# Self attentions with fourfold spread keys, 64-row score tiles and block-diagonal values

**Trace summary.** How to read it: one execution, slowest core, us unless ns; L and a number is a source line. 1 busy time by engine, 2 the same in 40 slices (tenths; PEclk the granted TensorE clock), 3 DMA queues, 4 the chain that set the end, 5 groups by cost and what they waited for, 6 DMA issues and landing times. The chain is left out here.

```text
span 1977.7 us, 54076 instructions
## 1 busy us (share of the span) xinstructions
PE 1669.1 (84%) x22251; PEld 1421.5 (72%) x22251; DVE 956.9 (48%) x2107; ACT 748.9 (38%) x1700; POOL 447.1 (23%) x627
## 2 busy tenths in 40 slices
PE   6999845789997899886899969997698988878895
PEld 5888645669995778664788758984577966666784
DVE  5665373241115888635412167765656744434413
ACT  3555372124332555432133336652224322333222
POOL 3443102012212444110244322210102200010241
PEclk9999855679998999876899989998898979676898
DMA  4111000049882211001599843321001163000596
GB/s 140 51 52 30 5 0 3 4 178 335 327 304 100 61 46 51 6 3 66 176 312 315 267 165 95 94 79 46 4 26 37 39 228 98 4 1 4 174 309 213
DMA packets 82024, 220.01 MB, mean 111 GB/s; under 512 B 19160, under 2 KB 35032, under 8 KB 74656
## 3 DMA queue, kind: packets, MB, share of 16 engines
q1 hardware_dynamic: 69888, 191.11, 29.4%
q0 software_dynamic: 8160, 22.29, 3.0%
q10 hardware_dynamic: 3776, 3.67, 0.6%
HBM read 201.62 MB, written 15.34 MB: 110 GB/s over the span
## 5 line engine op out<-in xcount | busy, mean ns | idle before, releaser
L2325 PEld LDWEIGHTS ps<-xt,w 128*128 128x128 f32 x1728 | 202.1, 192 | 38.6 <-issue 28.6
L2325 PE MATMUL ps<-xt,w 128*128 128x128 f32 x1728 | 211.1, 277 | 19.3 <-DMA w<-in_L_ffn_w 14.6
L2378 ACT ACTIVATE g<-ps,b 128x128 f32<-128x128 f32 x340 | 125.0, 368 | 244.8 <-PE ps L2325 223.0
L2335 PE MATMUL ps<-w,g 128*128 128x256 f32 x864 | 201.0, 380 | 0.0
L2335 PEld LDWEIGHTS ps<-w,g 128*128 128x128 f32 x864 | 157.5, 190 | 18.6 <-ACT g L2378 0.4
L2414 POOL DMA_INDIRECT x<-rows,token x85 | 83.1, 978 | 262.5 <-DVEq L2514 237.6
L2419 POOL DMA_INDIRECT results<-y,dest x85 | 83.6, 984 | 256.0 <-DVE y L2547 256.0
L2539 DVE COPY xt<-ps 128x256 f32<-128x256 f32 x85 | 36.1, 424 | 196.4 <-PE ps L2315 196.4
L2547 DVE COPY y<-ps 128x256 f32<-128x256 f32 x85 | 36.1, 425 | 161.7 <-PE ps L2335 161.7
L767 PE MATMUL ps<-c,w 128*128 128x258 f32 x512 | 95.3, 298 | 7.4 <-DVE pt L1078 5.6
L777 PE MATMUL ps<-w,c 128*128 128x256 f32 x512 | 90.6, 290 | 0.5 <-issue 0.5
(11 more groups left out here) (449 smaller groups left out, 3760.4 us busy)
## 6 DMA issues: line engine op xcount, KB each, us to landing
w<-in_L_ffn_w SPq DMA_DIRECT2D x124, 512.0 KB, 5.0
w<-in_L_ffn_w SPq DMA_DIRECT2D x46, 1024.0 KB, 5.1
c<-in_ctx SPq DMA_DIRECT2D x96, 258.0 KB, 2.8
rows<-in_w_L_xattn SPq DMA_DIRECT2D x32, 192.0 KB, 2.5
rows<-in_w_L_xattn SPq DMA_DIRECT2D x8, 768.0 KB
c<-in_w_L_xattn SPq DMA_DIRECT2D x8, 514.0 KB
raw<-in_L_ffn_w SPq DMA_DIRECT2D x16, 256.0 KB, 2.7
tails<-in_w_L_xattn SPq DMA_DIRECT2D x5, 768.0 KB, 7.6
```

What stands on the lines that cost most here:

```text
L2325: mm = nc.tensor.matmul(hidden_bank(par, h), b.w1[:, par, c, h * P:(h + 1) * P], b.xt[:, par, c, :], start=c == 0, stop=c == DC - 1)
L2335: mm = nc.tensor.matmul(k.ps[:, YB + par, 0:D], b.g[:, par, h, :], b.w2[:, par, h, :], start=h == 0, stop=h == HC - 1)
L2378: nc.scalar.activation(b.g[:, par, h, :], hidden_bank(par, h), func, bias=b.b1[:, par, h:h + 1]).then_inc(s.g_ready, 1)
```

**Starting point.**

- median of three runs: 1973.27 us (1969.93 to 1978.62)
- profiled execution, own time: 1979.57 us
- its span: 1977.7 us, mean granted TensorE clock 0.876
- PE, PEld busy: 84%, 72%
- DVE, ACT, POOL busy: 48%, 38%, 23%
- value products (line 1519), all four stages: PE 59.8 us busy, 24.5 us idle before them

**Reference program.**

```python
q = jnp.einsum('bld,dhe->blhe', x, Wq)          # k and v alike
a = jnp.einsum('bqhd,bkhd->bhqk', q, k) / Dh ** 0.5
a = jnp.where(mask, a, NEG_INF)                 # L0_attn and L3_attn
a = jax.nn.softmax(a, axis=-1)
o = jnp.einsum('bhqk,bkhd->bqhd', a, v)
return jnp.einsum('blhe,hed->bld', o, Wout)
```

**Modification.** The keys are spread instead of the queries, in four copies, each zeroed but for one head of four, so that 64 rows of channels give the scores of four heads: 16 matmuls a tile and set, of 128 columns. Queries are then on partitions for all heads alike; a score tile takes two banks, and banks, scores and probabilities are doubled. The values go into a buffer `vx` that GpSimd clears, and DMAs write four heads' values onto its diagonal blocks; a value product has 128 rows, 68 columns and four heads, and there are 16 a tile. Scores are made two tiles ahead. The columns of the value weights are permuted on the host (`fourths`). In the attentions with one set, ScalarE spreads two of the four copies and GpSimd the others (VectorE for the first tile); in `L0_attn`, each of the three engines spreads one set.

```diff
+def clear_diagonal(k, v, vx, cleared):
+    k.nc.gpsimd.memset(v[:, :, :, 16:17], 1.0).then_inc(cleared, 1)
+    for half in range(2):
+        k.nc.gpsimd.memset(vx[:, half * 4:(half + 1) * 4].rearrange("p i b e g d -> p (i b e g d)"), 0.0).then_inc(cleared, 1)
+
+def spread_values(k, sp, v, vx, half):
+    tiles = slice(half * 4, (half + 1) * 4)
+    for b_ in range(BT):
+        for e in range(4):
+            sp.dma_start(vx[e * S:(e + 1) * S, tiles, b_, e].rearrange("p i g d -> p i (g d)"),
+                         v[b_ * S:(b_ + 1) * S, tiles, 4 * e:4 * e + 4, :].rearrange("p i g d -> p i (g d)")).then_inc(
+                             k.values_spread[half], 16)
...
 def prepare(...)
             load_early(k, sp, s, early, ahead)
+            if diagonal is not None:
+                sp.wait_ge(s.diagonal_cleared, 2)
+                for q in range(2):
+                    sp.wait_ge(*taken(len(units) - 2 + q, 0))
+                spread_values(k, sp, *diagonal, 0)
...
+            if diagonal is not None:
+                clear_diagonal(k, *diagonal, s.diagonal_cleared)
...
 def self_attention(...)
+        @block.sync
+        def _(sp):
+            if len(sets) == 1:
+                spread_values(k, sp, v, vx, 1)
...
                 if causal:
-                    for r in range(4):
+                    for r in range(2):
                         rows = slice(r * S, (r + 1) * S)
-                        for c in range(DC):
-                            nc.tensor.matmul(k.ps[c * 64:(c + 1) * 64, SB + r, 0:P], k.same[rows, :],
-                                             spread(k.causal[rows, :], BT, 1), start=True, stop=False, skip_group_check=True)
-                for b_ in range(BT):
-                    for m, (_, keys) in enumerate(sets):
-                        for r in range(4):
-                            rows = slice(r * S, (r + 1) * S)
-                            for c in range(DC):
+                        nc.tensor.matmul(k.ps[:, at + r, 0:DC * P], k.causal[rows, :], spread(k.ident[rows, rows], DC * 4, 1),
+                                         start=True, stop=False, skip_group_check=True)
+                for m, (queries, _) in enumerate(sets):
+                    for c in range(DC):
+                        for r in range(2):
+                            rows = slice(r * 64, (r + 1) * 64)
+                            for b_ in range(BT):
                                 own = i * P + b_ * S
-                                last = nc.tensor.matmul(k.ps[c * 64:(c + 1) * 64, SB + r, b_ * S:(b_ + 1) * S],
-                                                        b.qx[rows, i % 2, m, c, b_, :, :], keys[rows, c, own:own + S],
+                                last = nc.tensor.matmul(k.ps[b_ * S:(b_ + 1) * S, at + r, c * P:(c + 1) * P],
+                                                        queries[rows, c, own:own + S],
+                                                        kx[rows, i % 2, m, c, :, b_ * S:(b_ + 1) * S],
...
             def probs_values(i):
+                if i == 0:
+                    pe.wait_ge(k.values_spread[0], first_half)
+                if i == 4:
+                    pe.wait_ge(k.values_spread[1], second_half)
                 pe.wait_ge(s.turned_ready, i + 1)
-                for h in range(16):
-                    for b_ in range(BT):
-                        rows = slice(b_ * S, (b_ + 1) * S)
-                        last = nc.tensor.matmul(k.ps[rows, PB, h * 17:(h + 1) * 17], b.pt[rows, h % 8 // 2, h // 8, h % 2, :],
-                                                v[rows, i, h, :], start=True, stop=True)
+                for r in range(2):
+                    for c in range(DC):
+                        g = 2 * c + r
+                        for b_ in range(BT):
+                            last = nc.tensor.matmul(k.ps[b_ * S:(b_ + 1) * S, PB, g * 68:(g + 1) * 68],
+                                                    b.pt[:, 2 * r + c, b_ * S:(b_ + 1) * S], vx[:, i, b_, :, g, :],
+                                                    start=True, stop=True)
...
             scores(0)
+            scores(1)
             for i in range(NT):
                 turn_probs(i)
-                if i + 1 < NT:
-                    scores(i + 1)
+                if i + 2 < NT:
+                    scores(i + 2)
...
 def phase_features(...)
+        @block.gpsimd
+        def _(pool):
+            clear_diagonal(k, *diagonal, s.diagonal_cleared)
+
+        @block.sync
+        def _(sp):
+            for half in range(2):
+                sp.wait_ge(s.diagonal_cleared, half + 2)
+                spread_values(k, sp, *diagonal, half)
```

More of the change, by code:

```diff
@@ L56, in constants @@
     out["seq4"] = (p[:, None] // S == np.arange(BT)[None, :]).astype(f)
-    out["causal"] = np.where(np.arange(S)[None, :] <= (p % S)[:, None], 0.0, NEG).astype(f)
+    out["causal"] = np.where((p % S)[:, None] <= (p % S)[None, :], 0.0, NEG).astype(f)
     out["first"] = (p[:, None] == (p[None, :] // S) * S).astype(f)
@@ L63, in constants @@
     out["half2"] = (p[:, None] // 16 % 2 == np.arange(2)[None, :]).astype(f)
-    out["same"] = (p[:, None] % S == np.arange(2 * S)[None, :] % S).astype(f)
+    out["quarter4"] = (p[:, None] // 16 % 4 == np.arange(4)[None, :]).astype(f)
     out["tail4"] = ((p[:, None] < 2 * BT) & (p[:, None] % BT == np.arange(BT)[None, :])).astype(f)
@@ L120, in wo_rows, with fourths @@
     return np.concatenate([w, np.zeros((P - ng * hd,) + w.shape[1:], w.dtype)]) if ng * hd < P else w
+def fourths(w):
+    return w.reshape(-1, 4, 4, 16).transpose(0, 2, 1, 3).reshape(w.shape)
 def conv_blocks(w):
@@ L152, in packs @@
     lam = np.repeat(g("lambda_raw"), 16)
-    out["L0_attn"] = [("wq", chunks(g("Wq"))), ("wk", chunks(g("Wk"))), ("wv", chunks(g("Wv"))),
+    out["L0_attn"] = [("wq", chunks(g("Wq"))), ("wk", chunks(g("Wk"))), ("wv", chunks(fourths(g("Wv")))),
                       ("wqp", chunks(g("Wqp"))), ("wkp", chunks(g("Wkp"))), ("wo", chunks(g("Wo"))),
@@ L169, in packs @@
     out["L3_attn"] = [("wq", chunks(g("Wq").reshape(D, D))), ("wk", chunks(g("Wk").reshape(D, D))),
-                      ("wv", chunks(g("Wv").reshape(D, D))), ("wo", chunks(g("Wout").reshape(D, D)))]
+                      ("wv", chunks(fourths(g("Wv").reshape(D, D)))), ("wo", chunks(g("Wout").reshape(D, D)))]
     g = lambda k: i[f"L3_ffn_{k}"]
@@ L174, in heads @@
         return np.repeat(w.reshape(-1, 4, 16), 4, axis=1).reshape(-1, D)
-    out["L3_gqa"] = [("wq", chunks(g("qw"))), ("wk", chunks(heads(g("kw")))), ("wv", chunks(heads(g("vw")))),
+    out["L3_gqa"] = [("wq", chunks(g("qw"))), ("wk", chunks(heads(g("kw")))), ("wv", chunks(fourths(heads(g("vw"))))),
                      ("wo", chunks(g("ow"))), ("bq", column(g("qb"))), ("bk", column(heads(g("kb")).reshape(-1))),
-                     ("bv", row(heads(g("vb")).reshape(-1))), ("bo", row(g("ob"))),
+                     ("bv", row(fourths(heads(g("vb")).reshape(1, -1)))), ("bo", row(g("ob"))),
                      ("gamma", row(g("norm1_w"))), ("gamma2", row(g("norm2_w")))]
@@ L342, in load_early @@
         sp.wait_ge(s.early_loaded, 16 * len(early))
+def clear_diagonal(k, v, vx, cleared):
[9 more added lines that the diff above has]
+                             k.values_spread[half], 16)
 def prepare(k, src, z, ht=None, padded=None, jobs=(), token_major=(), gain=None, shift=None, w_at=None,
-            early=(), clear_early=None, fold=None, ahead=(), known=False, once=False, logits=None):
+            early=(), clear_early=None, fold=None, ahead=(), known=False, once=False, logits=None, diagonal=None):
     nc = k.nc
@@ L1458, in _, with self_attention @@
             settle(NT - 1)
-def self_attention(k, w, qt, kt, v, into, causal=False, relu=False, scale=0.25, more=(), after=None):
+def self_attention(k, w, sets, kx, v, vx, into, causal=False, relu=False, scale=0.25, after=None):
     nc = k.nc
-    sets = [(qt, kt), *more]
     SB, TB, PB, OB, YB = 0, 4, 5, 6, 7
@@ L1467, in self_attention, with spreader, spreads, spread_due @@
     names = ("spread_act spread_dve spread_pool scores_done max_ready shifted probs_ready turned_done turned_ready pv_done "
-             "sums_ready rsum_ready o_ready ot_done ot_ready y_done y_added y_biased ones_set noted settled x_shifted scaled rooted "
+             "sums_ready rsum_ready o_ready ot_done ot_ready y_done y_added y_biased noted settled x_shifted scaled rooted "
              "inverted x_added z_ready z_turned")
+    def spreader(i, m, e):
+        if len(sets) == 1:
+            return "act" if e < 2 else "dve" if i == 0 else "pool"
+        if i == 0 and m == 2 and e < 2:
+            return "dve"
+        return ("act", "dve", "pool")[m]
+    def spreads(engine, i):
+        return [(m, e) for m in range(len(sets)) for e in range(4) if spreader(i, m, e) == engine]
+    def spread_due(engine, i):
+        return sum(len(spreads(engine, j)) for j in range(i + 1))
```

(136 more changed lines are left out.)

7 lines of the change are left out of this document (3 added, 4 removed).

**Predicted.** The prediction took TensorE to set the pace where the change acts. Its sum: 1973.3 - 29 (values) - 7 (one-set scores) - 14 (three-set stage) + 9 (costs) = 1932 us, range 1908 to 1960.

**Effect.** Faster: a run takes 4.2% less time than it did.

The changed kernel takes 1888.81 us (median of four runs, 1885.24 to 1889.39) against 1971.6 us (four runs): a ratio of 0.9583, 95% interval 0.9557 to 0.9609.

The account below looks back on a forecast made before the run.

Parts of the forecast that it names:

- TensorE sets the pace: Where the change acts, TensorE is the limit; value products 17.0 us busy plus 7.3 idle, then 14.2 plus 7.3.
- Value products: Attention tiles: 64 small matmuls become 16, busy and idle 2.7 us to about 1.0; credited 0.9 a tile, 29 us.
- Scores: Score products, 32 a set to 16: 7 us over 24 one-set tiles, 14 us in the three-set stage.
- The terms were added: Whole kernel: gains of 29, 7 and 14 us and costs of 9 us were simply summed to 1932 us.
- Lookahead adds little: Attention loops: scoring two tiles ahead gains little, as waits for probabilities are short; no us credited.
- Costs of 9 us: Clearing, spreading the values and a longer start: 3 us charged in each of three stages.
- up to 11.7 us for clearing a half: GpSimd clears two halves of the diagonal buffer, up to 11.7 us each, hidden under projections in part.
- The rival: Clearing and spreading delay the first value product 20 us in each of three stages, about 1983 us; slower given 0.07.

**Why the prediction missed the size.**

The prediction forecast 1932 us, a gain of 41 us; the kernel took 1888.8 us, a gain of 83. The direction was right and the main mechanism was named only in part.

The main cause of the measured outcome is the number of TensorE's instructions. Before the change the attentions' loops of eight tiles ran at the pace at which TensorE got its instructions. They come over a DMA queue in packets of 16 KB, about 255 matmul and weight load records each, and one came in 3.7 to 4.3 us in each of the four loops. With the products cut back to the old number and everything else of the change kept, the kernel took 1974.9 us, a ratio to before of 0.9993 (0.9966 to 1.002). And doubling the streamed columns of the scores cost that kernel 0.9 us, but the changed one 21.4 us: with many instructions the array waits for them, with few its own work counts.

*TensorE sets the pace, and idle time named "issue" beside the value products is what the change removes.* The engine was right; that the pauses mark a pace for the whole loop was not seen. In the kernel before, one pause of 2.15 us began as an instruction packet started, and all 26 such pauses over 0.7 us ended 2.27 to 2.90 us after a packet's start. All idle time in "issue" makes only 36.5 of the 214.6 us of the four loops, but the loops shrank by 91.9 us.

*Value products: 2.7 us a tile of busy and idle time, about 1.0 us after, credited with only 0.9 us of the difference because of overlap; 29 us.* This is the step that failed. With the value products alone cut in four the kernel lost 45.3 us, and with the scores already cut the same cut lost 63.6 us (1911.3 to 1974.9); the difference without a discount, 1.7 us a tile, would have been 54 us. The likely reason is that time under a supply limit is not shared with neighbours, whose instructions wait in the same stream. The price after was near: 5.9 us busy for 256 records of eight tiles, 0.74 us a tile.

*Scores: 0.3 us a tile in three attentions, 1.7 us in the one whose scores sum three products (the three-set attention); 21 us.* With score products alone cut in two the kernel lost 22.5 us. The sum held by luck: the one-set tiles lost about 0.1 us each and the three-set tiles 2.9.

*The terms were added.* This failed too, as they do not add: 45.3 and 22.5 us make 67.8, both cuts together lost 86.1. While either part alone is small, the loops have some slack against the supply. Of the 42 us between the forecast and the measured gain, about 18 are this, 16 the value term, 6 the costs and 1.5 the scores.

*Lookahead adds little.* It held: with scores one tile ahead the kernel took 1882.7 us, an interval of ratios that overlaps that of the change.

*Costs of 9 us, and up to 11.7 us for clearing a half.* The kernel with both cuts, which pays all of these costs, is 3 us above the kernel before. Clearing took 3.7 us a half and in the second attention ended 10 us before GpSimd's next work; outside the loops the changed program grew by 1.7 us (90.2 us less in the span, 91.9 us less in the loops). The rival, in which clearing and spreading hold up the attentions by 20 us each, did not come. Smaller waits are there: in the second attention after, GpSimd adds the bias, 4.5 us, before it spreads the third tile's keys, and TensorE stood idle for 4.1 us at that tile's scores; the fourth attention's loop has a wait of the same length for spread keys.

How the sum could have been made from the rows: a tile of the three-set attention had 346 matmul records and as many weight loads, 692 instructions or 2.7 packets, and at one packet in 4.05 us (all four loops together: 214.6 us, 53 packets) this makes 11.0 us, where 11.5 was measured. A one-set tile without a mask has 202 records, 1.58 packets, 6.4 us against 6.2 to 6.5; with a mask 218 records and 6.9 us against 6.4. The pace is taken from the same loops, so this shows that one pace fits all four, not more. After the change 142 and 74 records make 4.5 and 2.4 us, less than the periods of 6.1 and 3.7, so that other limits take over.

The granted clock (the mean over a loop, as a share of full speed) rose from 0.55-0.69 to 0.83-0.92, and the output products, whose code is unchanged, went from a mean of 606 to 405 ns in the second attention. That accompanies the gain rather than making it. In three kernels with nearly the same number of instructions a packet took 4.05 us over the four loops at a mean clock of 0.61 (before), 4.15 us at 0.76 (products cut back) and 4.04 us at 0.91 (cut back, with doubled columns), and the whole times lie within 5 us of each other. How much of the gain the clock gives once the supply has slack was not tried apart. The Trainium skill, on the page "TensorE: Matmul & The Clock Gate", section "What's actually happening", says that throttled is the default and activity releases it. The trace agrees in part: in the three-set loop the clock was 0.58 with the pauses and is 0.92 with few of them. Pauses alone do not account for it: with the products cut back it was 0.68 with 17.7 us of "issue" before that loop's score and value products, and with doubled columns besides 0.95 with 14.7 us.

The Trainium skill's page "Runtime: NRT & Kernel Launch", section "Instruction fetch mechanics", says that instructions are refilled in blocks of 16 KiB, 256 instructions each, and that crossing a block is mostly hidden, since dispatch is slower than the fill. The block size agrees with the packets here. That it is hidden does not hold for these loops: TensorE issued 128 matmul records with their weight loads, one block, in 1.26 us, and the packets came 4 us apart.

**What to carry to other kernels.**

Where an engine pauses in "issue", count its instructions in the stretch, weight loads included, divide by the instructions of a packet, and multiply by the time between packets of the instruction queue. If that gives the stretch's time, fewer and larger instructions shorten it until another limit takes over (here 214.6 us of loops became 122.7), and columns and clock are worth little until the supply has slack. A quick test is to double the work of each instruction without adding any: if the time stays and most of the idle time in "issue" stays too, the supply sets it. The second half is needed, as the granted clock can change between the two runs (here from 0.68 to 0.95 in one loop) and hide the added work. Compare the ends of the pauses with the starts of packets as well, as three pauses in "issue" after the change do not fit such a start.

**What the runs showed of the hardware.**

- Instruction packets of one engine came no faster than one in about 4 us over a whole loop (3.74 to 4.42 us in the loops above that were bound by them), and no two of them started closer than 3.27 us in any of the eight traces. A pause ended a median of 2.37 us after a packet's start, while the page counts the queue as 0.5% of the DMA engines' span. Why packets lie 4 us apart rather than 2.4 was not settled.
- Twice the streamed columns in all score products cost 0.9 us in 1975 where the supply was the limit, and 21.4 us where it was not.
- The granted clock of a loop was 0.68, and 0.95 with doubled columns, with 17 packets in both, and 17.7 and 14.7 us of "issue" before its score and value products.
